# First weight matrix of a feed forward loaded under the attention before it, and three of its token tiles prepared beside the output projection

### What does this kernel compute?

```python
def _L0_ffn_ref(x, w1, conv_w, conv_b, w2):
    ...
    h = bit_linear(x, w1)                       # act_quant rows of x, ternary w1
    h = depthwise_conv1d(h.transpose(0, 2, 1), conv_w, conv_b)   # 3 taps
    h = h.transpose(0, 2, 1)
    h = jax.nn.silu(h)
    return bit_linear(h, w2)

x = L0_attn_a_inputs
x = x + _L0_attn_a_ref(_layernorm(x, axis=-1), L0_attn_a_W_qkv, L0_attn_a_W_out)
x = x + _L0_ffn_ref(_layernorm(x, axis=-1), L0_ffn_w1, L0_ffn_conv_w, L0_ffn_conv_b, L0_ffn_w2)
x = x + _L0_attn_b_ref(_layernorm(x, axis=-1), L0_attn_b_Wq, ..., L0_attn_b_ln_b)
x = x + _L0_ffn_ref(_layernorm(x, axis=-1), L0_ffn_w1, L0_ffn_conv_w, L0_ffn_conv_b, L0_ffn_w2)
return x
```

### What was edited?

`W1T` now lies where `XLNT` lay, and SyncE issues its four loads in the attention, behind the first four residual tiles and a wait for the last pair's projections. The feed forward's token tiles 0, 1 and 2 are loaded in the output projection's loop, after tiles 4, 5 and 9; VectorE takes their statistics after tiles 6, 7, 10 and quantizes them after tiles 8, 9, 12; TensorE transposes them after tiles 9, 10, 14. The feed forward itself begins with the four loads of `W2T`, then the fourth token tile. The other buffers of the feed forward are laid out in a new order so that those used early cover only what the attention has finished with. The helpers `xin`, `xtr`, `xln`, `xev`, `xrs`, `xstat`, `xscale`, `xround` become functions `ffn_x...` at the top with unchanged bodies, called by both stages.

```diff
+def ffn_xin(s, g, S, src, j):
+    if j >= 2:
+        s.wait_ge(S["xn"], j - 1)
+    s.dma_start(g["XIN"][:, (j % 2) * D:(j % 2 + 1) * D],
+                bass.AP(g["dr"][src].tensor, j * 128 * D, [[D, 128], [1, D]])).then_inc(S["ldx%d" % (j % 2)], 16)
...
+PRE_LOAD = (4, 5, 9)
+PRE_STAT = (6, 7, 10)
+PRE_QUANT = (8, 9, 12)
+PRE_XTR = (9, 10, 14)
...
 def attn_sp
     for j in range(4):
         xload(TT + j)
+    s.wait_ge(S["proj"], 8 * DC)
+    for q in range(4):
+        s.dma_start(free_ap(g["W1T"], q * 1024, [[DH, 8], [1, 1024]]),
+                    bass.AP(dr["w1q"].tensor, q * 1024,
+                            [[8 * DH, 128], [DH, 8], [1, 1024]])).then_inc(SF["ldw1_%d" % q], 16)
     for j in range(TT):
         s.wait_ge(S["oadd"], j + 1)
...
             xload(TT + j + 2)
+        if j in PRE_LOAD:
+            k = PRE_LOAD.index(j)
+            s.wait_ge(S["pv"], P.steps)
+            s.wait_ge(S["stx%d" % k], 16)
+            ffn_xin(s, g, SF, dst, k)
...
 def attn_pe
         i.then_inc(S["oproj"], 1)
+        if j in PRE_XTR:
+            ffn_xtr(t, g, SF, PRE_XTR.index(j))
...
 def attn_act
+    s.wait_ge(S["pv"], P.steps)
+    s.wait_ge(S["proj"], 8 * DC)
+    s.wait_ge(SF["xpad"], 1)
+    for j in range(3):
+        ffn_xln(s, g, SF, j)
+        ffn_xev(s, g, SF, j)
...
 def attn_pool
+    p_.wait_ge(S["proj"], 8 * DC)
+    p_.memset(free_ap(g["XQT"], 0, [[XW, DC], [1, 1]]), 0.0).then_inc(SF["xpad"], 1)
+    for j in range(3):
+        ffn_xrs(p_, g, SF, j)
...
 def attn_dve
         v.tensor_tensor(x, SC[j % 2][:], x, OP.add).then_inc(S["oadd"], 1)
+        if j in PRE_STAT:
+            ffn_xstat(v, g, SF, PRE_STAT.index(j))
+        if j in PRE_QUANT:
+            if j == PRE_QUANT[0]:
+                v.wait_ge(S["pv"], P.steps)
+            ffn_xscale(v, g, SF, PRE_QUANT.index(j))
+            ffn_xround(v, g, SF, PRE_QUANT.index(j))
...
 def ffn_sp
-    xin(0)
-    xin(1)
-    for q in range(4):
-        s.dma_start(free_ap(g["W1T"], q * 1024, [[DH, 8], [1, 1024]]),
-                    bass.AP(dr["w1q"].tensor, q * 1024,
-                            [[8 * DH, 128], [DH, 8], [1, 1024]])).then_inc(S["ldw1_%d" % q], 16)
-    xin(2)
     for q in range(4):
         s.dma_start(g["W2T"][:, q * 8192:(q + 1) * 8192],
                     bass.AP(dr["w2q"].tensor, q * 8192,
                             [[HC * D, 128], [1, 8192]])).then_inc(S["ldw2_%d" % q], 16)
-    xin(3)
+    ffn_xin(s, g, S, src, 3)
...
 def ffn_pe
-    xtr(0)
-    xtr(1)
-    xtr(2)
...
 def ffn_act
-    for j in range(3):
-        xln(j)
-    for j in range(3):
-        xev(j)
...
 def ffn_pool
-    p_.memset(free_ap(g["XQT"], 0, [[XW, DC], [1, 1]]), 0.0).then_inc(S["xpad"], 1)
-    for j in range(3):
-        xrs(j)
...
 def ffn_dve
-    for j in range(3):
-        xstat(j)
-    for j in range(3):
-        xscale(j)
-        xround(j)
...
                 sb(st, "W1T", DC * DH, FP8); sb(st, "W2T", HC * D, FP8)
+                sb(st, "HS", RING * TCH)
+                sb(st, "PAD0", 128)
                 sb(st, "XIN", 2 * D); sb(st, "XN", 2 * D); sb(st, "XQ", 2 * D, BF16)
-                sb(st, "XQT", 3 * DC * XW, BF16); sb(st, "XRES", 4 * D)
-                sb(st, "HS", RING * TCH); sb(st, "HQ", QRING * TCH, BF16)
-                sb(st, "AM", 1024); sb(st, "AMF", TCH); sb(st, "AB", 1024)
+                sb(st, "AM", 1024); sb(st, "XRES", 4 * D); sb(st, "PAD1", 128)
+                sb(st, "XQT", 3 * DC * XW, BF16)
+                sb(st, "HQ", QRING * TCH, BF16)
+                sb(st, "AMF", TCH); sb(st, "AB", 1024)
```

More of the change, by code:

```diff
@@ L46, in barrier, with ffn_xtr @@
         eng.wait_ge(S["bar_" + o], k)
+def ffn_xin(s, g, S, src, j):
[3 more added lines that the diff above has]
+                bass.AP(g["dr"][src].tensor, j * 128 * D, [[D, 128], [1, D]])).then_inc(S["ldx%d" % (j % 2)], 16)
+def ffn_xtr(t, g, S, j):
+    t.wait_ge(S["xq"], j + 1)
+    if j:
+        t.wait_ge(S["xcol"], j)
+    for c in range(DC):
+        i = t.transpose(g["f_t"][:, c * 128:(c + 1) * 128],
+                        g["XQ"][:, (j % 2) * D + c * 128:(j % 2) * D + (c + 1) * 128],
+                        g["CID"][:])
+    i.then_inc(S["xtr"], 1)
@@ new lines, in ffn_xln, with ffn_xev @@
+def ffn_xln(s, g, S, j):
+    XIN, XN = g["XIN"], g["XN"]
+    s.wait_ge(S["xrs"], j + 1)
+    if j >= 2:
+        s.wait_ge(S["xq"], j - 1)
+    s.activation(XN[:, (j % 2) * D:(j % 2 + 1) * D], XIN[:, (j % 2) * D:(j % 2 + 1) * D],
+                 AF.Identity, scale=g["RS"][:, j % 2:j % 2 + 1],
+                 bias=g["RS"][:, 2 + j % 2:3 + j % 2]).then_inc(S["xn"], 1)
+def ffn_xev(s, g, S, j):
+    XQT = g["XQT"]
+    i = j // 2
+    s.wait_ge(S["xtr"], j + 1)
+    if i >= 3:
+        s.wait_ge(S["h"], HC * (i - 2))
+    s.activation(free_ap(XQT, (i % 3) * DC * XW + 1 + (j % 2) * 128, [[XW, DC], [1, 128]]),
+                 free_ap(g["f_t"], 0, [[128, DC], [1, 128]]), AF.Copy)
+    if j % 2 == 0 and j:
+        s.activation(free_ap(XQT, ((i - 1) % 3) * DC * XW + XW - 1, [[XW, DC], [1, 1]]),
+                     free_ap(g["f_t"], 0, [[128, DC], [1, 1]]), AF.Copy)
+    if j % 2 == 1 and j < TT - 1:
+        if i >= 2:
+            s.wait_ge(S["h"], HC * (i - 1))
+        s.activation(free_ap(XQT, ((i + 1) % 3) * DC * XW, [[XW, DC], [1, 1]]),
+                     free_ap(g["f_t"], 127, [[128, DC], [1, 1]]), AF.Copy)
+    s.drain().then_inc(S["xcol"], 1)
@@ new lines, in ffn_xrs, with ffn_xstat @@
+def ffn_xrs(p_, g, S, j):
+    RS = g["RS"]
+    p_.wait_ge(S["xvar"], j + 1)
+    if j >= 2:
+        p_.wait_ge(S["xn"], j - 1)
+    b = j % 2
+    p_.tensor_tensor(RS[:, b:b + 1], RS[:, 4 + b:5 + b], RS[:, 8:9], OP.pow
+                     ).then_inc(S["xpow"], 1)
+    p_.wait_ge(S["xpow"], j + 1)
+    p_.tensor_tensor(RS[:, 2 + b:3 + b], RS[:, 6 + b:7 + b], RS[:, b:b + 1], OP.mult
+                     ).then_inc(S["xrs"], 1)
+def ffn_xstat(v, g, S, j):
+    XIN, F, RS = g["XIN"], g["FSC"], g["RS"]
+    b = j % 2
+    v.wait_ge(S["ldx%d" % b], 16 * (j // 2 + 1))
+    if j >= 2:
+        v.wait_ge(S["xrs"], j - 1)
+    v.bn_stats(F[:, 0:6], XIN[:, b * D:b * D + 512])
+    v.bn_stats(F[:, 6:12], XIN[:, b * D + 512:(b + 1) * D])
+    v.drain()
+    v.bn_aggr(F[:, 12:14], F[:, 0:12])
+    v.drain()
+    v.tensor_scalar(RS[:, 4 + b:5 + b], F[:, 13:14], LN_EPS, None, OP.add)
+    v.tensor_scalar(RS[:, 6 + b:7 + b], F[:, 12:13], -1.0, None, OP.mult)
+    v.drain().then_inc(S["xvar"], 1)
@@ new lines, in ffn_xscale, with ffn_xround @@
+def ffn_xscale(v, g, S, j):
+    XN, F = g["XN"], g["FSC"]
+    b = j % 2
+    v.wait_ge(S["xn"], j + 1)
+    v.tensor_reduce(F[:, 16:17], XN[:, b * D:(b + 1) * D], AX.X, OP.max,
+                    apply_absolute_value=True)
+    v.drain()
+    v.tensor_scalar(F[:, 18 + b:19 + b], F[:, 16:17], 1e-5, 1.0 / 127, OP.max, OP.mult)
+    v.drain()
+    v.reciprocal(F[:, 20 + b:21 + b], F[:, 18 + b:19 + b])
+    v.drain()
+def ffn_xround(v, g, S, j):
+    XN, F = g["XN"], g["FSC"]
+    b = j % 2
+    if j >= 2:
+        v.wait_ge(S["xtr"], j - 1)
+    x = XN[:, b * D:(b + 1) * D]
+    v.tensor_scalar(x, x, F[:, 20 + b:21 + b], MAGIC, OP.mult, OP.add)
+    v.drain()
+    v.tensor_scalar(g["XQ"][:, b * D:(b + 1) * D], x, MAGIC, F[:, 18 + b:19 + b],
+                    OP.subtract, OP.mult).then_inc(S["xq"], 1)
@@ L342, in place, with attn_sp @@
             serve(1 << 59)
-def attn_sp(s, g, S, which, src, dst):
+def attn_sp(s, g, S, SF, which, src, dst):
     P = Plan(which)
@@ L435, in attn_sp, with attn_pe @@
             xload(TT + j + 2)
+        if j in PRE_LOAD:
[3 more added lines that the diff above has]
+            ffn_xin(s, g, SF, dst, k)
     for k in range(4):
         s.wait_ge(S["stx%d" % k], 16 * (TT // 4))
-def attn_pe(t, g, S, which):
+def attn_pe(t, g, S, SF, which):
     P = Plan(which)
@@ L617, in attn_pe, with attn_act @@
         i.then_inc(S["oproj"], 1)
-def attn_act(s, g, S, which):
+        if j in PRE_XTR:
+            ffn_xtr(t, g, SF, PRE_XTR.index(j))
+def attn_act(s, g, S, SF, which):
     P = Plan(which)
@@ L678, in attn_act, with attn_pool @@
                      bias=LC[:, 28 + c % 2:29 + c % 2]).then_inc(S["exp"], 1)
-def attn_pool(p_, g, S, which):
+    s.wait_ge(S["pv"], P.steps)
[4 more added lines that the diff above has]
+        ffn_xev(s, g, SF, j)
+def attn_pool(p_, g, S, SF, which):
     P = Plan(which)
@@ L761, in attn_pool, with attn_dve @@
             cast(WV[:, w[0] * D:(w[0] + 1) * D])
-def attn_dve(v, g, S, which):
+    p_.wait_ge(S["proj"], 8 * DC)
+    p_.memset(free_ap(g["XQT"], 0, [[XW, DC], [1, 1]]), 0.0).then_inc(SF["xpad"], 1)
+    for j in range(3):
+        ffn_xrs(p_, g, SF, j)
+def attn_dve(v, g, S, SF, which):
     P = Plan(which)
@@ L1034, in ffn_sp @@
 def ffn_sp(s, g, S, src, dst):
-    dr, X, XR = g["dr"], g["XIN"], g["XRES"]
+    dr, XR = g["dr"], g["XRES"]
     xs, xd = dr[src].tensor, dr[dst].tensor
[L1038 to L1042, removed]
-    xin(0)
-    xin(1)
-    for q in range(4):
```

(40 more changed lines are left out.)

### What does the profiler show before the change?

One profiled execution on the slowest core, in us unless ns is written; L12 is line 12 of the kernel. 1 busy time (PEld: TensorE's weight loads), 2 busy tenths in 40 slices (PEclk: granted clock), 3 DMA queues, 4 the chain that ended last, 5 costly groups with the idle time before them and its releaser, 6 DMA issues.

```text
span 2776.8 us, 54710 instructions; the slowest of 8 cores (2752.4 to 2776.8 us)
## 1 busy us (share of the span) xinstructions
PE 2250.1 (81%) x17540; PEld 1282.5 (46%) x17540; DVE 1729.3 (62%) x3514; ACT 1615.2 (58%) x2215; POOL 632.3 (23%) x552
## 2 busy tenths in 40 slices
PE   4888888783688888895799999999883678787897
PEld 2434443432455555552345555555531455555553
DVE  3377777424778888884324454445333788888885
ACT  2567788803555555550259999999912655555551
POOL 2222222000122323333232222221000032332332
PEclk9999989896799999998899999999996799999999
DMA  7576775275001111002511000100046101111000
GB/s 208 152 214 203 214 216 188 69 244 180 31 9 46 47 46 39 31 31 76 163 66 32 17 17 17 47 2 2 2 164 222 39 9 47 46 46 39 32 31 31
DMA packets 103864, 230.24 MB, mean 83 GB/s; under 512 B 8226, under 2 KB 57508, under 8 KB 102564
## 3 DMA queue, kind: packets, MB, share of 16 engines
q1 hardware_dynamic: 103588, 226.75, 25.4%
HBM read 184.78 MB, written 41.94 MB: 82 GB/s over the span
## 4 chain that ended last, share of the span: by engine, by line
PE 41%; DVE 16%; DVEq 16%; issue 9%; ACT 7%; DMA 7%; SPq 1%; POOL 1%; ACTq 1%; POOLq 0%
PE f_y L1118 7%; PE s L524 7%; ACT PR L676 5%; DVEq L1340 4%; PE f_h L1102 4%; DVEq L1350 4%; DVE T L1338 4%; PE o0b L546 4%; PE m0b L484 4%; PE s L472 3%; PE o1b L546 3%; DVE HQ L1384 2%; PE m0a L484 2%; DVE U L1341 2%; ACT T L1201 2%
## 5 line engine op out<-in xcount | busy, mean ns | idle before, releaser
L676 ACT ACTIVATE PR<-s,LC 128x1024 bf16<-128x1024 f32 (+1 forms) x832 | 840.1, 1068 | 157.7 <-PE s L524 117.3
L1118 PE MATMUL f_y<-W2T,HQ 128*128 128x512 fp8e4 x2048 | 544.4, 395 | 141.0 <-DVE HQ L1384 124.2
L1102 PE MATMUL f_h<-XQT,W1T 128*128 128x258 bf16 x4096 | 585.0, 291 | 84.4 <-DVE U L1341 78.5
L1102 PEld LDWEIGHTS f_h<-XQT,W1T 128*128 128x128 fp8e4 x4096 | 418.0, 104 | 268.8 <-issue 128.8
L1267 POOL TENSOR_TENSOR HS<-HS,SB 128x1024 f32<-128x1024 f32 x128 | 331.6, 2619 | 343.6 <-ACT SB L1230 343.4
L1210 ACT ACTIVATE HS<-U 128x256 f32<-128x256 f32 x512 | 211.0, 412 | 336.6 <-DVE U L1341 332.0
L1201 ACT ACTIVATE T<-f_h,CONVB,CONVP 128x256 f32<-128x256 f32 x512 | 284.3, 555 | 164.9 <-PE f_h L1102 160.3
L524 PE MATMUL s<-QT,KT 64*128 64x512 bf16 (+3 forms) x1664 | 325.5, 386 | 47.7 <-ACT PR L676 43.7
L1118 PEld LDWEIGHTS f_y<-W2T,HQ 128*128 128x128 bf16 x2048 | 199.8, 100 | 337.6 <-issue 193.8
L1338 DVE SCALAR_TENSOR_TENSOR T<-f_h,CONVP,T 128x256 f32<-128x256 f32 x512 | 245.9, 480 | 173.4 <-ACT T L1201 134.2
L1341 DVE SCALAR_TENSOR_TENSOR U<-f_h,CONVP,T 128x256 f32<-128x256 f32 x512 | 247.7, 484 | 39.4 <-issue 1.3
(11 more groups left out here) (158 smaller groups left out, 2672.0 us busy)
## 6 DMA issues: line engine op xcount, KB each, us to landing
WU<-w SPq DMA_DIRECT2D x64, 512.0 KB, 5.8
AXIN<-w SPq DMA_DIRECT2D x44, 512.0 KB, 5.2
AXIN<-x SPq DMA_DIRECT2D x32, 512.0 KB, 5.7
AXIN<-xb SPq DMA_DIRECT2D x32, 512.0 KB, 5.8
WST<-wqkv SPq DMA_DIRECT2D x24, 512.0 KB, 7.6
xa<-AXIN SPq DMA_DIRECT2D x16, 512.0 KB, 3.5
XIN<-xa SPq DMA_DIRECT2D x16, 512.0 KB, 5.1
W1T<-w1q SPq DMA_DIRECT2D x8, 1024.0 KB, 15.6
```

Of the source, the lines that this page charges most:

```text
L676: s.activation(free_ap(PR, (n % PRING) * 1024 + r * 128, w), free_ap(SC[n % 2], r * 128, w), AF.Exp, scale=0.125, bias=LC[:, 28 + c % 2:29 ...
L1102: mm = t.matmul(g["f_h%d" % (n % 3)][:, 0:XW], W1T[:, d * DH + ch * 128:d * DH + (ch + 1) * 128], XQT[:, x0 + d * XW:x0 + (d + 1) * XW], s ...
L1118: mm = t.matmul(g["f_y%d" % (2 * k + half)][:], HQ[:, (m % QRING) * TCH + k * 128:(m % QRING) * TCH + (k + 1) * 128], W2T[:, ch * D + half ...
```

### How fast was the old version?

| what | value |
| --- | --- |
| time, median of 3 runs | 2779.05 us (2775.81 to 2779.69) |
| the profiled execution's own time | 2778.31 us |
| its span, slowest core (core 4) | 2776.8 us |
| span of the 8 cores | 2752.4 to 2776.8 us |
| granted TensorE clock, mean of a core | 0.917 to 0.924 |
| busy: PE / DVE / ACT / POOL | 81% / 62% / 58% / 23% |
| the chain that ended last: PE / DVE / DVEq / issue / ACT / DMA | 41% / 16% / 16% / 9% / 7% / 7% |
| DMA, mean over the span | 83 GB/s |

### Did it help?

The edit saved 1.4% of the run time.

The changed kernel takes 2740.32 us (median), against 2779.69 us for the kernel before on the same chip: ratio 0.9856, 95% interval 0.9839 to 0.9874, about 40 us less.

The account below looks back on a forecast made before the run. Transfers were taken to bound the kernel where the change acts. Savings of 29 - 17 = 12 us in the first layer half and 29 - 9 = 20 in the second gave 32 us, so 2747 us, between 2726 and 2762.

Parts of the forecast that it names:

- Saving of 29 us per feed forward: Start of each feed forward: the fourth token tile arrives about 24 us after attention's last store instead of 53, saving some 29 us.
- W1 is not hidden in attention a: Attention a: residual loads ahead of W1 begin only at 555 us, so its 4.2 MB fall into the busy output projection.
- 17 us for attention a's projection: Attention a's output projection: 5.8 MB in all cost some 17 us, with the preparation's round trips hidden among them.
- 9 us for attention b's projection: Attention b's output projection: three token tiles add 1.6 MB, 6 us; with quantizing and round trips, 9 us together.
- The strongest way to slower: Output projection: loads, additions and quantizing wait in turn, each growing by over 30 us; about 2787 us, slower given 0.03.

### Why was the prediction right?

The prediction was 2747 us, 32 us less than before; measured were 2740.3 us, about 40 less. The main cause is the one that was forecast: the first feed forward matmul no longer stands behind the 4 MB of the first weight matrix, W1, and the preparation of three token tiles. It started 47.6 and 43.3 us after the last residual addition of the output projection before the change, and 3.7 and 3.8 us after it (medians of the cores); the feed forward kept less of this, as it then stopped at the fourth token tile. From the last residual addition to VectorE's work on the fourth token tile it took 55.1 and 50.7 us before the change and 24.2 and 19.2 us after it (medians again), 62.4 us saved in both feed forwards. The output projections gave back 22.6 us (60.6 to 83.2) in attention a and 6.9 us (61.4 to 68.3) in attention b. That leaves 32.9 us, where the forecast had 32; that these two are so near is in part luck, since the starts gave 4.4 us more than was summed up, attention a's projection took 5.6 more and attention b's 2.1 less.

- *Saving of 29 us per feed forward.* Right: 30.9 and 31.5 us. It rested on reading a new wait before it existed, VectorE standing still for the fourth tile behind the 4 MB of the second weight matrix, W2. The changed kernel shows that wait (13.83 us idle), and a run with only that tile's load moved ahead of W2 took 2721.3 us, about 20 less, with 1.18 us of idle time left. So the change took some 31 us out of each start and left another 12 and 8 us in them. The Trainium skill's page "DMA: Bandwidth & Descriptors", section "Queues, rings and completion order", says that each DMA engine takes the descriptors of a ring in order, though later ones may finish their writes first. The traces agree as far as they show it: the same 512 KB landed 13.9 us after its issue behind W2 and within 4.7 us ahead of it.
- *W1 is not hidden in attention a.* Right. SyncE issues in order; W1's loads stand behind the residual loads, these behind the last store of the ternary weights at 550 us, and the projection began at 552 us. With W1 alone moved into the attention, attention a's projection grew by 12.4 us and attention b's, where W1 comes in on an idle queue over 70 us before the projection, not at all (60.1 against 61.4).
- *17 us for attention a's projection.* Too small: 22.6. The step was to count the 5.8 MB that come in and hold the preparation's round trips over VectorE, ScalarE and TensorE to be covered by them. Its 17 us don't follow from its own rate: at 275 GB/s, 5.8 MB are 21 us. And the round trips are not covered: with the tokens alone prepared there the projection grew by 10.1 us, where their bytes were put at 6, with W1 alone by 12.4, where 4.2 MB at 275 GB/s are 15, and with both by 22.6, about the sum of the two runs. TensorE, which before the change ran its matmuls there almost without a wait, shows both parts; its rows before, and behind them those after:

```profile
...
PE s L613 <- DVE AXIN L1012: 0.2, 1, 0.2
...
PE s L734 <- DVE AXIN L1147: 11.0, 1, 11.0
PE f_t L64 <- DVE XQ L149: 6.7, 2, 5.2
...
```

(Engine, line, waited for: us in total, times, longest.) After the change it waits 11.0 us for the addition of the residual behind W1, 6.7 us for quantized tiles, and is busy 4.7 us longer (57.7 to 62.4). W1's wait falls early, at the fifth residual tile (15.09 us idle on VectorE), the transposes' waits later, behind the tenth and eleventh tile. That this is why they add up was not tested apart from the bytes: the rate over the projection hardly changed (271 to 267 GB/s), so the bytes of both together fit the growth as well.
- *9 us for attention b's projection.* Nearly right: 6.9. It was put down to 6 us of bytes and to round trips on top, and the runs don't part the two: the DMA rate over the projection was 225 GB/s before and 227 after, so that 1.6 MB fit the growth, and TensorE's waits name the round trip as well: 4.5 us for quantized tiles, and 3.2 us more of busy time (57.3 to 60.5, three transposes of 0.6 us in it), against 2.0 us less of waiting for residuals.

TensorE's waits in attention b's projection, first before and then after the change:

```profile
...
PE s L613 <- DVE AXIN L1012: 2.3, 2, 1.3
...
PE f_t L64 <- DVE XQ L149: 4.5, 2, 3.4
PE s L734 <- DVE AXIN L1147: 0.3, 1, 0.3
...
```

- *The strongest way to slower*, loads, additions and quantizing each waiting for the other until a projection grows by over 30 us, did not come; attention a was nearest to it. There the whole change wins 8.3 us (115.7 to 107.4), in attention b 24.6 (112.1 to 87.5).

The two places give 32.9 of the 40 us (34.3 of 39.7 on core 4). On core 4, the rest lies outside them: attention a's projection starts 2.2 us earlier, and 3.3 us are gained between the fourth tile of the first feed forward and attention b's projection. What those are was not settled; spans of one kernel's cores differ by more. The granted clock of core 4 was higher after the change (0.925 against 0.917); whatever that is worth, all that core 4 gained outside the two places is 5.4 us.

The two parts need each other at the feed forward's start: the tokens alone took 26.3 us out of both starts, W1 alone 25.6, both together 62.4. By the ratios (0.65%, 0.57% and 1.44%) the difference is within the intervals. With the tokens ready and W1 late, TensorE waits 18.6 us for W1; with W1 there and the tokens late, it waits 26.8 us for quantized tiles.

### What carries over to other kernels?

Before a load is moved ahead of a barrier, read on the issuing engine what stands ahead of it in program order: here the same lines hid 4 MB in one attention and put them into the busiest stretch of the other. After removing a wait, look for what the next consumer's load stands behind; one small load moved ahead of a large one was worth another 20 us here, half of what the whole change brought. Do not count on two additions to a stage hiding in each other: look where the waits of each fall, and use the same rate for all terms of a sum of bytes.

### What was not expected of the hardware?

SyncE was held by issuing itself: in attention a four loads of 1 MB of W1 took it 14.73 us (9.96 us at the start of the feed forward before the change), and the four of W2, of equal size but in pieces of 8 KB and not of 1 KB, 3.13 us. Other transfers on the queue are a part of it at most: in attention b, where nothing else of the kernel moved, the same four loads of W1 still took SyncE 9.20 us (6.5 to 9.6 on the 8 cores, against 10.2 to 15.2 in attention a). That the length of the pieces is the reason was not tested. The stores of the finished tiles, next in its order, were issued only then, and the chain to the fifth residual, for which VectorE waited 15.09 us, runs over this issuing, a store of 9.80 us and the refill of 5.38 us. How much of W1's 12.4 us comes of this holding, and how much of its bytes in the queue ahead of the store and the refill, no run parts.
